# Layer 0: exponentials kept in PSUM and weighed from there, and the layer norm's last step on GpSimd

## The diff under test

The exponentials are written back over the scores in PSUM, and the weighing reads them there and writes `prob`. The banks are now free for the next scores when the weighing is done (`attn`) and no longer when the exponentials are (`exp_done`). VectorE's epsilon step and its normalising step are gone; GpSimd does epsilon, power, shift and the scale and shift of `y` into `x`, with a drain between each two. The residual of graph g now waits for GpSimd to have finished graph g-2 before it overwrites `y`.

```diff
     def root(self, pool, g):
 
-        p = g % 2
+        nc, p = self.nc, g % 2
+        rstd, shift = self.rstd[p][:], self.shift[p][:]
         pool.wait_ge(self.var_done, g + 1)
-        self.nc.gpsimd.tensor_tensor(self.rstd[p][:], self.veps[p][:], self.sh.minus_half[:, 0:1], ALU.pow).then_inc(self.rstd_done, 1)
+        nc.gpsimd.tensor_scalar(self.veps[p][:], self.mv[p][:, 1:2], 1.0, LN_EPS, ALU.mult, ALU.add)
+        pool.drain()
+        nc.gpsimd.tensor_tensor(rstd, self.veps[p][:], self.sh.minus_half[:, 0:1], ALU.pow)
+        pool.drain()
+        nc.gpsimd.tensor_scalar(shift, self.mv[p][:, 0:1], rstd, -1.0, ALU.mult, ALU.mult)
+        pool.drain()
+        nc.gpsimd.tensor_scalar(self.sh.x[:, g, :], self.y[p][:], rstd, shift, ALU.mult, ALU.add).then_inc(self.ln_done, 1)
...
         for c in range(HEAD_PAIRS):
-            last = nc.scalar.activation(self.prob[s][:, c, :], self.ps_score[s][:, c * N:(c + 1) * N], ACT.Exp,
+            block = self.ps_score[s][:, c * N:(c + 1) * N]
+            last = nc.scalar.activation(block, block, ACT.Exp,
                                         bias=self.negmax[s][:, c:c + 1], accum_out=self.rowsum[s][:, c:c + 1])
...
         for c in range(HEAD_PAIRS):
-            last = nc.vector.scalar_tensor_tensor(out=self.prob[s][:, c, :], in0=self.prob[s][:, c, :], scalar=self.weight[s][:, c:c + 1],
+            last = nc.vector.scalar_tensor_tensor(out=self.prob[s][:, c, :], in0=self.ps_score[s][:, c * N:(c + 1) * N], scalar=self.weight[s][:, c:c + 1],
                                                   in1=self.gate[m % 2][:, gg, :], op0=ALU.mult, op1=ALU.add)
...
+
+        wait(dve, self.ln_done, g - 1)
         nc.vector.tensor_tensor(self.y[gg][:], self.ps_out[:, 0:D], self.xb[m % 2][:, gg, :], ALU.add).then_inc(self.res_done, 1)
         dve.wait_ge(self.res_done, g + 1)
         chain.link(nc.vector.bn_stats(self.stats[:], self.y[gg][:]))
-        chain.link(nc.vector.bn_aggr(self.mv[gg][:], self.stats[:]))
-
-        wait(dve, self.rstd_done, g - 1)
-        nc.vector.tensor_scalar(self.veps[gg][:], self.mv[gg][:, 1:2], LN_EPS, None, ALU.add).then_inc(self.var_done, 1)
+        nc.vector.bn_aggr(self.mv[gg][:], self.stats[:]).then_inc(self.var_done, 1)
 
     def norm(self, dve, g):
-        gg = g % 2
-        dve.wait_ge(self.rstd_done, g + 1)
-        self.nc.vector.tensor_scalar(self.sh.x[:, g, :], self.y[gg][:], self.mv[gg][:, 0:1], self.rstd[gg][:],
-                                     ALU.subtract, ALU.mult).then_inc(self.ln_done, 1)
+        pass
...
         nodes = slice((g % 2) * N, (g % 2 + 1) * N)
         pe.wait_ge(self.proj_sb, 1 + PIECE_ORDER.index((m, KB)))
 
-        wait(pe, self.exp_done, 2 * g)
+        wait(pe, self.attn, 2 * g)
```

More of the change, by code:

```diff
@@ L250, in __init__ @@
         self.stats = sb("stats", [N, 6])
-        self.mv, self.veps, self.rstd = ([sb(f"{x}{p}", [N, w]) for p in range(2)] for x, w in (("mv", 2), ("veps", 1), ("rstd", 1)))
+        self.mv, self.veps, self.rstd, self.shift = ([sb(f"{x}{p}", [N, w]) for p in range(2)] for x, w in (("mv", 2), ("veps", 1), ("rstd", 1), ("shift", 1)))
         self.ps_score, self.ps_prob_t, self.ps_proj = sh.banks[0:2], sh.banks[2:4], sh.banks[4:6]
@@ L263, in __init__ @@
         (self.proj_done, self.proj_sb, self.scores, self.max_done, self.exp_done, self.attn, self.turned, self.turned_sb, self.ctx_done,
-         self.ctx_sb, self.out_done, self.res_done, self.exp_adj_done, self.gate_done, self.xb_done, self.var_done, self.rstd_done,
+         self.ctx_sb, self.out_done, self.res_done, self.exp_adj_done, self.gate_done, self.xb_done, self.var_done,
          self.ln_done) = map(
             sem, ("proj_done proj_sb scores max_done exp_done attn turned turned_sb ctx_done ctx_sb out_done res_done exp_adj_done "
-                  "gate_done xb_done var_done rstd_done ln_done").split())
+                  "gate_done xb_done var_done ln_done").split())
     def sync(self, sp):
@@ L629, in vector @@
             self.weigh(dve, chain, g + 1, 0)
-            if g >= 2:
-                self.norm(dve, g - 2)
             self.weigh(dve, chain, g + 1, 1)
-        elif g >= 2:
-            self.norm(dve, g - 2)
         if g >= 1:
@@ L1031, in tensor @@
             if g == 1:
-                pe.wait_ge(self.layer0.exp_done, 2 * G)
+                pe.wait_ge(self.layer0.attn, 2 * G)
             split_product(nc, self.ps_proj[g % 2][:], halves, self.w.slabs()).then_inc(self.proj_done, 1)
```

## What the kernel has to compute

```python
dots = einsum('bhid,bhjd->bhij', q, k) * scale          # 128 x 128 per head
dots = where(m2, dots, -big)
attn = softmax(dots, axis=-1) * 0.33
attn = attn + 0.33 * adj + 0.33 * exp(-dist)            # dist is adj here
out  = einsum('bhij,bhjd->bhid', attn, v)               # heads joined, then @ W_out + b_out
x    = layernorm(x + out)                               # (y - mean) / sqrt(var + 1e-5), 256 features
```

## Where the time went without the edit

| what | value |
|---|---|
| time, median of 3 runs | 306.82 us (305.57 to 307.44) |
| profiled execution: its time, its span | 305.81 us, 303.7 us |
| PE busy | 262.6 us (86%) |
| VectorE (DVE) busy | 248.3 us (82%) |
| ScalarE (ACT) busy | 209.4 us (69%) |
| GpSimd (POOL) busy | 123.0 us (40%) |
| L390, exponential, 128x128, PSUM to SBUF, x128 | 378 ns each |
| L336, GpSimd's power, 128x1, x16 | 600 ns each |
| L815, GpSimd's epsilon on one column, in later layers | 192 ns each |
| L823, GpSimd's shift, 128x1, in later layers | 272 ns each |
| L1353, GpSimd's scale and shift of 128x256, in layer 3 | 549 ns each |

### Profiler output for the unedited kernel

The page is one execution under the profiler, slowest core; times in us unless marked ns, Lnnn a source line. Parts: engine busy times, 40 slices in busy tenths (PEclk is TensorE's granted clock), DMA queues, the critical chain, the costliest instruction groups (busy, mean ns, idle before and its releaser), DMA issues.

```text
span 303.7 us, 6239 instructions; the slowest of 8 cores (299.9 to 303.8 us)
## 1 busy us (share of the span) xinstructions
PE 262.6 (86%) x1908; PEld 190.7 (63%) x1908; DVE 248.3 (82%) x774; ACT 209.4 (69%) x621; POOL 123.0 (40%) x222
## 2 busy tenths in 40 slices
PE   7457899999999999999969899998899999667840
PEld 7345677778787778777746565554666677445610
DVE  2785779879898898888889869998698997989871
ACT  2362787868868597578673746878787886687860
POOL 0015040130603405041083254446566656176885
PEclk9997999999999999999997999999999999999985
DMA  7989990000000000000021033343222122323411
GB/s 163 168 209 347 341 294 22 2 2 2 2 0 2 1 2 2 2 2 0 0 38 36 10 61 69 69 72 69 36 51 55 37 37 41 65 38 66 141 71 69
DMA packets 31169, 20.46 MB, mean 67 GB/s; under 512 B 26144, under 2 KB 27296, under 8 KB 30752
## 3 DMA queue, kind: packets, MB, share of 16 engines
q1 hardware_dynamic: 31136, 20.06, 27.2%
HBM read 11.67 MB, written 2.10 MB: 45 GB/s over the span
## 4 chain that ended last, share of the span: by engine, by line
PE 37%; DVE 23%; issue 10%; POOLq 7%; ACT 7%; POOL 6%; DMA 6%; SPq 2%; DVEq 0%; ACTq 0%
PE bank L86 19%; DVE a_prob L519 7%; DMA a_xt<-in_xt 6%; ACT a_prob L390 5%; PE bank L721 5%; POOLq L821 4%; POOL n_y L1369 3%; PE bank L694 3%; PE bank L683 2%; PE bank L707 2%; PE bank L1249 2%; DVE a_negmax L507 2%; PE bank L1255 2%; POOLq L816 2%; POOL n_shift L823 2%
## 5 line engine op out<-in xcount | busy, mean ns | idle before, releaser
L390 ACT ACTIVATE a_prob<-bank,a_negmax 128x128 f32<-128x128 f32 x128 | 45.0, 378 | 24.0 <-DVE a_negmax L507 24.0
L323 POOL TENSOR_TENSOR a_gate<-a_exp_adj,s_adj 128x256 f32<-128x256 f32 x8 | 6.3, 790 | 84.8 <-ACT a_exp_adj L384 64.4
L86 PE MATMUL bank<-a_xt_hi,a_w_hi 128*128 128x256 f16 x128 | 35.6, 278 | 4.6 <-DVE a_w_lo L564 3.9
L519 DVE SCALAR_TENSOR_TENSOR a_prob<-a_prob,a_weight,a_gate 128x128 f32<-128x128 f32 x128 | 38.5, 362 | 1.1
L86 PE MATMUL bank<-a_xt_lo,a_w_hi 128*128 128x256 f16 x128 | 35.5, 277 | 0.0
L86 PE MATMUL bank<-a_xt_hi,a_w_lo 128*128 128x256 f16 x128 | 35.4, 276 | 0.0
L721 PE MATMUL bank<-a_w_out,a_ctx_t 128*128 128x256 f32 x128 | 30.8, 383 | 0.0
L390 ACT ACTIVATION_READ_ACCUMULATOR a_prob<-bank,a_negmax 128x1 f32 x128 | 27.8, 217 | 0.0
L336 POOL TENSOR_TENSOR a_rstd<-a_veps,s_minus_half 128x1 f32<-128x1 f32 x16 | 9.6, 600 | 41.2 <-DVE a_veps L534 41.1
L721 PEld LDWEIGHTS bank<-a_w_out,a_ctx_t 128*128 128x128 f32 x128 | 23.5, 193 | 3.1
L829 ACT ACTIVATE s_x<-n_y,n_shift,n_rstd 128x256 f32<-128x256 f32 x39 | 23.0, 593 | 3.1 <-POOL n_shift L823 3.1
(11 more groups left out here) (193 smaller groups left out, 771.8 us busy)
## 6 DMA issues: line engine op xcount, KB each, us to landing
a_xt<-in_xt SPq DMA_DIRECT2D x8, 256.0 KB, 14.2
s_x<-in_x SPq DMA_DIRECT2D x2, 1024.0 KB, 16.8
result<-s_x SPq DMA_DIRECT2D x7, 256.0 KB, 2.1
a_w_raw<-in_w_qkv SPq DMA_DIRECT2D x3, 512.0 KB, 6.1
s_adj_t<-in_adj_t SPq DMA_DIRECT2D x1, 1024.0 KB, 19.3
s_adj<-in_adj SPq DMA_DIRECT2D x1, 896.0 KB, 20.8
a_w_out<-in_w_out SPq DMA_DIRECT2D x1, 512.0 KB, 19.3
b_w_in<-in_w SPq DMA_DIRECT2D x1, 512.0 KB, 18.6
```

The costliest lines, as they stand in the source:

```text
L86: last = nc.tensor.matmul(dst, left[a][kt], right[b][kt], start=i == 0, stop=i == len(passes) - 1)
L390: last = nc.scalar.activation(self.prob[s][:, c, :], self.ps_score[s][:, c * N:(c + 1) * N], ACT.Exp, bias=self.negmax[s][:, c:c + 1], acc ...
L519: last = nc.vector.scalar_tensor_tensor(out=self.prob[s][:, c, :], in0=self.prob[s][:, c, :], scalar=self.weight[s][:, c:c + 1], in1=self. ...
```

## Measured

The edit saved 1.5% of the run time.

| | before | changed |
|---|---|---|
| time, median of 4 runs each | 306.6 us (305.57 to 307.44) | 301.3 us (300.55 to 304.46) |
| profiled execution: its time, its span | 305.81 us, 303.7 us | 301.87 us, 299.8 us |
| TensorE / VectorE / GpSimd busy, slowest core | 262.6 / 248.3 / 123.0 us | 262.9 / 237.7 / 143.0 us |

The ratio of the times is 0.9854, 95% interval 0.981 to 0.9898: faster by 1.5%. The same changed kernel measured again later, on another chip, gave 300.65 us against 306.3 us, ratio 0.9818 (0.9741 to 0.9894). Some executions are several per cent slower, with one die at a lower clock: the times given here leave them out, and each ratio is an estimate of its own with its 95% interval, near the quotient of the two medians and not always equal to it.

What follows compares the result with a forecast made beforehand. Layer 0 was taken as bound by TensorE, then by VectorE with ScalarE's exponentials between. Saving 3.9 us, less 0 to 1.0 us at layer 1 and some tenths for disturbance, gave about -3: 303.8 us, between 301.3 and 306.8.

Steps and rivals of the forecast that it cites:

- the first half of layer 0 would gain nothing: Layer 0's first stretch, 48.74 to 94.20 us: TensorE paces at 9.1 us per graph, VectorE has spare time, gain nothing.
- 7 graphs would save 3.9 us by VectorE's two steps: Layer 0's second stretch: VectorE loses normalising (405 ns) and epsilon (154 ns), about 0.56 us per graph, 3.9 us.
- about as long from PSUM: Exponential and weighing in PSUM: expected to last about as long as before, 378 ns and 362 ns.
- The ceiling of 4.2 us: Layer 0's second stretch: at TensorE's own pace the 7 graphs would save 7 x 0.6 = 4.2 us.
- The new wait for the score banks: TensorE before the next scores: costs nothing, since the same graph's transposes ahead of them already wait for the weighing.
- GpSimd has room for 1.0 us more per graph: GpSimd's added norm work: 192 + 272 + 549 ns per graph, about 1.0 us, held by its idle time.
- Up to 1.0 us given back at the start of layer 1: Last graph's norm stands ahead of layer 1's norms in GpSimd's list; the chain may carry 0 to 1.0 us.
- Some tenths: VectorE disturbed by GpSimd's added work: some tenths of a us given back from the saving.
- The sum of about -3 us: Whole kernel: -3.9 us, given back 0 to 1.0 us at layer 1 and some tenths by GpSimd disturbing VectorE.

## Review

### Why the prediction was right, and where it was not

The main cause, outright: in the second half of layer 0 VectorE set the pace, at 9.7 us per graph, and the change brought it down to TensorE's pace of 9.1 us, in two ways that pay in full only together. VectorE lost its normalising and its epsilon step, and its weighings, now reading one SBUF tile in place of two, are no longer held: before, two of the 128 lasted 1.36 and 1.43 us in place of 0.35 us, because GpSimd's sum of x and b_out (1.27 us) ran beside them. From graph 8 to graph 15 the change took 4.2 us off (68.60 to 64.38 us), and 4.6 us off layer 0 from graph 1's scores to its last product (144.98 to 140.38 us; these and the figures below are medians of the cores in one profiled execution). With the norm moved to GpSimd and nothing else, layer 0 fell by 1.1 us; with exponentials and weighing in PSUM and the norm left on VectorE, by 1.9 us on the cores without a drop of TensorE's clock; with both by 4.6 us.

- That the first half of layer 0 would gain nothing, as TensorE paces it: right, 63.30 and 63.29 us. VectorE's saved time became waiting for scores.
- That 7 graphs would save 3.9 us by VectorE's two steps: this is the step that was wrong, though the total hid it. It was sized as if VectorE's other instructions would keep their length. With the norm moved alone layer 0 fell by 1.1 us, and these 7 graphs by 0.8 us: GpSimd's longer list pushed its sum of x and b_out onto VectorE's steps. In the 7 graphs VectorE's weighings and its multiplications of the weights by lambda were held (they waited beside GpSimd's work) for 4.9 us in sum (core 0), where weighings had been held for 2.1 us. With the same sum left out as well, the kernel with the norm moved fell by a further 3.0 us, without PSUM. On top of PSUM the norm is worth 2.7 us (143.04 to 140.38 us); there TensorE's pace is the limit.
- That weighing and exponential last "about as long from PSUM": right for the ordinary one (347 ns before, 342 ns after; exponential 378 to 351 ns), wrong for what counted. The mean of 362 ns was read as one length. It was 347 ns and two of 1.36 and 1.43 us, both where VectorE paced. Leaving out GpSimd's sum in the kernel before, and nothing else, took 1.75 us off layer 0.
- The ceiling of 4.2 us for these 7 graphs from TensorE's own pace: right, they gave 4.2 us. With another 0.55 us per graph taken from VectorE the changed kernel gained only 1.06 us more.
- The new wait for the score banks costs nothing: right, TensorE's waits show none for them.
- That GpSimd has room for 1.0 us more per graph: it had, though the three new steps took 1.3 us by their means (239, 366 and 683 ns). GpSimd still waits 19.6 us for VectorE ahead of its norms.
- Up to 1.0 us given back at the start of layer 1: it was nothing. The layers behind took 124.52 us before and 124.57 us after, though GpSimd's norms are on the chain of waits there.
- "Some tenths" for GpSimd disturbing VectorE: right in size with PSUM, where no weighing is held and the multiplications by lambda are, for 0.8 us in the 7 graphs. Without PSUM it was 4.9 - 2.1 = 2.8 us more than before.

The sum of about -3 us was therefore too small: 301.3 us came, at the edge of the range given, 2.5 us below the 303.8 us forecast. The two unheld weighings, which the sum did not have, are 2.1 us of VectorE's time. That the 3.9 us by VectorE's two steps came near the 4.2 us measured for the 7 graphs is luck: it took the unheld weighings to bring them. The Trainium skill ("SBUF — State Buffer", section "Who interferes with whom") states that a VectorE instruction with two SBUF inputs contends with a GpSimd instruction that reads SBUF. The held weighings agree with it (1.36 and 1.43 us).

### What to carry to other kernels

Look at the minimum, median and maximum of an instruction that stands on the path, not only at its mean; one of 1.4 us among many of 0.35 us was a wait on something else here, and the timeline of the other engines said on what. Moving work to GpSimd costs even where it idles: its later instructions shift, and where they meet VectorE's, VectorE can be held, here for 2.8 us more where it sets the pace. Taking one of the weighing's two inputs from PSUM took that away for the weighing (342 ns in place of 347), and not for steps of another kind, such as the multiplication by lambda. And two cuts on one engine don't add: count the gap to the next engine's pace first (0.6 us per graph here), and then ask whether the cuts reach it.

### What the runs showed of the hardware

- A weighing from SBUF that met GpSimd's sum of 1.27 us lasted 1.44 us at most, the sum's length and a little more. One of them began, by the records, 20 ns ahead of the sum (157.46 and 157.48 us) and was held all the same.
- A VectorE `tensor_scalar` can be held too: the multiplication by lambda (128x4) took up to 0.99 us beside that sum in the changed kernel (0.23 us in the median), and the normalising step (128x256) 0.83 and 0.97 us with PSUM alone used (0.41 us in the median).
- An exponential of 128x128 from PSUM took 351 ns when written to PSUM and 378 ns when written to SBUF (means). The Trainium skill, "ScalarE: Activation LUTs", section "Step-by-step: what each stage is for", calls PSUM the destination of lower latency; the rows agree.
- The weighing took 347 ns with both tensors in SBUF and 342 ns with one in PSUM (medians over the cores). The Trainium skill, "VectorE: DVE Perf Modes", section on the TRN2 errata, gives a VectorE instruction 58 cycles of fixed cost from SBUF and 120 from PSUM; by that PSUM would be 65 ns slower (an estimate from its table, at 0.96 GHz). The measurement decides: it was 5 ns faster.
- TensorE's clock fell to its lower level (1.2 of 2.4 GHz) late in layer 0 on all 8 cores of before, after TensorE had stood idle for 3.66 us waiting for a weighing (core 0). The windows of before, core 0, in the same columns as above (the granted clock is third from the end):

```profile
157.00:161.00 4.00, 1.26 (x8) 0.88 (x9) 3.86 (x12) 2.86 (x11) 1.67 (x2) 1.00 0.00 0
161.00:164.50 3.50, 3.50 (x22) 2.46 (x21) 3.23 (x9) 1.29 (x3) 1.60 (x2) 0.51 0.01 2
164.50:168.00 3.50, 3.50 (x22) 2.28 (x20) 2.41 (x7) 2.09 (x13) 0.89 (x1) 1.00 0.39 75
```

There VectorE hid most of it: the row maxima of graph 15 came 10.52 us after those of graph 14, and 9.45 us in the kernel without GpSimd's sum, on a core without a drop; the 1.07 us between them are the held weighing. In both profiles of the changed kernel no core showed a drop in layer 0. In the kernel with PSUM alone it came on 7 of 8 cores, on five of them late enough to cost 1.7 us; with the norm on GpSimd and its sum left out it came on 3 of 8, and these took 0.9 us longer than the other five from graph 8 to graph 15. So a drop has a price in some places. That TensorE's shorter idle (1.86 us at most late in layer 0 of the changed kernel, 3.66 us before) is what spared the changed kernel one is not shown by a run of its own.
